# Routing in three blocks, the slot block behind the residual, and the mask added by an accumulating DMA

## The diff under test

The routing block of a group is cut into three: the group scores at chunk 1, the experts at chunk 2, the weights at chunk 5 (3 in the last group). The rounding of the next x moves from chunks 2 and 3 to 3 and 4, that of a ctx tile from chunk 4 to 6 (one later in the first group), and the rounding leaves out its clamp to ±448. The position products move from chunk 5 to 7 and into bank 5, and the slot block goes behind `shift`; the down product `u` = 1 waits for it. The mask's loads, its two places in SBUF and the GpSimd addition go; GpSimd's queue issues one DMA a group that adds the row of DRAM to x in SBUF. Some waits and counts follow from this. The core of the diff:

```diff
         logit_ps = PS[2][0:2 * E, 0:G]
         score_ps = PS[3][:, 0:NT * E]
-        pos_ps = PS[3][:, 64:64 + NT * E].rearrange("p (t e) -> p t e", t=NT)
+        pos_ps = PS[5][:, 0:NT * E].rearrange("p (t e) -> p t e", t=NT)
...
                 first = isinstance(g, int) and g == 0
                 if front:
-                    if first:
-                        wait(sp, p_xm, 2)
                     wait(sp, st_out[1 - r], (g + r) * 16)
                     x_load(g + 1, 1 - r)
-                    wait(sp, p_xm, 2 * g + 2)
                     if first:
                         wait(sp, d_cq, 8)
-                    mask_load(g + 1)
                 if first:
...
             def add_mask(f, b):
-                pool.wait_ge(ld_mask, 16 * f + 16)
-                for j in range(NT):
-                    pool.wait_ge(a_v, 2 * f + j + 1)
-                    gp.tensor_tensor(xbuf[b][:, j, :], xbuf[b][:, j, :],
-                                     mask_first if isinstance(f, int) and f == 0 else mask_sb, ALU.add).then_inc(p_xm, 1)
+                pool.wait_ge(a_v, 2 * f + 2)
+                pool_carry(2 * f - 1)
+                row = rows(mask, f >> 2, 1).squeeze(0).partition_broadcast(P)
+                gp.dma_start(xbuf[b], row.unsqueeze(1).to_broadcast([P, NT, D]), accum_op=ALU.add).then_inc(p_xm, 16)
...
                     gp.tensor_tensor(rs2[:, j:j + 1], ve2[:, j:j + 1], expo[:, 0:1], ALU.pow).then_inc(p_rs, 1)
-            def fill_slots(g):
+            def fill_slots(g, front):
                 pool.wait_ge(d_route, g + 1)
-                pool_carry(g)
+                pool_carry(2 * g + (2 if front else 1))
                 for m in range(NT * TOPK):
...
                     add_mask(g + 1, 1 - r)
                     rstd2(g + 1)
-                fill_slots(g)
+                fill_slots(g, front)
...
             def fp8_round(v, scratch, dst):
-                ch.link(ve.tensor_scalar(v, v, FP8_MAX, -FP8_MAX, ALU.min, ALU.max))
                 ch.link(ve.tensor_scalar(scratch.bitcast(I32), v.bitcast(I32), EXPONENT_BITS, None, ALU.bitwise_and))
...
                 wait(dve, pe_xq, 2 * f)
+                wait(dve, d_q, 2 * f + j)
                 fp8_round(xn[j], scratch, xq[j]).then_inc(d_q, 1)
...
             for m in range(4):
                 dve.wait_ge(a_cv, m + 1)
+                wait(dve, d_cq, 2 * m)
                 fp8_round(ctx0[m], M_first, BIG[:, 2 * m * D:2 * (m + 1) * D]).then_inc(d_cq, 2)
...
                 for j in range(NT):
-                    dve.wait_ge(p_xm, 2 * f + j + 1)
+                    dve.wait_ge(p_xm, 16 * f + 16)
                     for h in range(2):
...
                 split_lo(n)
-            def route_picks(g):
+            def route_groups(g):
...
                     ch.do(ve.max_index(g_idx[:, j, :], g_top[:, j, :], ga[:, j, :]))
                 ch.sync()
+            def route_experts():
+                q = sc[:, :, :].rearrange("p t (g i) -> p (t g) i", i=EPG)
                 ch.link(ve.tensor_copy(g_idf[:, :, :], g_idx[:, :, :]))
...
                     ch.do(ve.max_index(e_idx[:, j, :], e_top[:, j, :], masked[:, j, :]))
                 ch.sync()
+            def route_weights():
                 ch.link(ve.tensor_copy(e_idf[:, :, :], e_idx[:, :, 0:TOPK]))
...
                     ve.tensor_tensor(h32[ic % 2], gup, bank[:, 0:G], ALU.mult).then_inc(d_h, 1)
                     if ic == 1:
-                        route_picks(g)
-                    if front and ic - first in (2, 3):
-                        x_round(g + 1, ic - first - 2, M_main)
-                    if ctx and ic - first == 4:
+                        route_groups(g)
+                    if ic == 2:
+                        route_experts()
+                    if ic == (5 if front else 3):
+                        route_weights()
+                    if front and ic - first in (3, 4):
+                        x_round(g + 1, ic - first - 3, M_main)
+                    if ctx and ic - first == 6:
                         ctx_round(g, 2 * g + 9, 1, 2 * g + 10)
-                    if ic == 6:
+                    if ic == 6 and not front:
                         route_slots(g)
                     dve.wait_ge(a_hh, n + 1)
                     ve.tensor_tensor(hT[1][:, ic, :], h32[ic % 2], hT[0][:, ic, :], ALU.subtract).then_inc(d_hl, 1)
                 if front:
                     residual(g + 1, 1 - r)
                     shift(g + 1)
+                    route_slots(g)
                 if first:
...
                 wait(pe, a_lg, f)
-                wait(pe, d_route, f)
+                wait(pe, a_sc, f)
                 for j in range(NT):
...
                                             start=True, stop=True)
                         ins.then_inc(pe_lt, 1)
-                    if ic == 5:
+                    if front and ic == 6:
+                        xq_transpose(g + 1)
+                    if ic == (KS - 1 if front else 5):
                         pe.wait_ge(d_picks, g + 1)
-                        pe.wait_ge(a_sc, g + 1)
+                        wait(pe, d_out, 4 * g)
                         wait(pe, d_route, g)
                         te.matmul(pos_ps[:, 0, :], tri[:, :], picks[:, 0, :], start=True, stop=False)
                         te.matmul(pos_ps[:, 0, :], ones[:, :], cumb[:, :], start=False, stop=True)
                         te.matmul(pos_ps[:, 1, :], tri[:, :], picks[:, 1, :], start=True, stop=False)
                         te.matmul(pos_ps[:, 1, :], ones[:, :], picks[:, 0, :], start=False, stop=False)
                         te.matmul(pos_ps[:, 1, :], ones[:, :], cumb[:, :], start=False, stop=True).then_inc(pe_pos, 1)
-                    if front and ic == 6:
-                        xq_transpose(g + 1)
                 if front:
                     cross(g + 1)
                 pe.wait_ge(d_hl, 8 * g + 7)
                 for u in range(4):
                     j, h = u // 2, u % 2
                     wait(pe, d_out, 4 * g + (u - 1 if u > 1 else 0))
+                    if u == 1:
+                        pe.wait_ge(d_route, g + 1)
                     if front and u in (2, 3):
```

More of the change, by code:

```diff
@@ L151, in moe_kernel @@
         ctx_ring = [BIG[:, 16384 + 2048 * s:16384 + 2048 * (s + 1)].bitcast(F32) for s in range(2)]
-        mask_sb = BIG[:, 20480:22528].bitcast(F32)
-        mask_first = X[:, 3 * D:4 * D]
         M_main = BIG[:, 22528:24576].bitcast(F32)
@@ L192, in moe_kernel @@
         ld_x = [sem(f"ld_x{b}") for b in range(2)]
-        ld_mask = sem("ld_mask")
         ld_ctx = [sem(f"ld_ctx{b}") for b in range(2)]
@@ L320, in ctx_load @@
                 sp.dma_start(ctx_ring[slot], rows(ctx_in, t * P, P)).then_inc(ld_ctx[slot], 16)
-            def mask_load(f):
-                sp.dma_start(mask_first if isinstance(f, int) and f == 0 else mask_sb, rows(mask, f >> 2, 1).squeeze(0).partition_broadcast(P)).then_inc(ld_mask, 16)
             for c in range(XCHUNKS):
@@ L334, in _ @@
             x_load(0, 0)
-            mask_load(0)
             for c in range(XCHUNKS, XCHUNKS + CCHUNKS):
@@ L406, in _ @@
             sp.wait_ge(pe_xa, 4 * GROUPS)
-            sp.wait_ge(p_xm, 2 * GROUPS)
             for m in range(6):
@@ L548, in _ @@
             pool.wait_ge(pe_xt, 4 * GROUPS)
-            gather(0, 0, SLOT_STEPS + 1, GROUPS)
-            gather(1, 1, SLOT_STEPS + 2, GROUPS + 1)
+            gather(0, 0, SLOT_STEPS + 1, 2 * GROUPS)
+            gather(1, 1, SLOT_STEPS + 2, 2 * GROUPS + 1)
             for b in range(2):
@@ L556, in expert @@
                 if more:
-                    steps, carries = e * 2 + (SLOT_STEPS + 2), e * 4 + (GROUPS + 2)
+                    steps, carries = e * 2 + (SLOT_STEPS + 2), e * 4 + (2 * GROUPS + 2)
                     pool.wait_ge(x_xt, e * 3 + 3)
@@ L564, in expert @@
                     steps = SLOT_STEPS + 2 + 2 * (E - 2) + (e - (E - 2))
-                    carries = 4 * (E - 2) + GROUPS + 2 + 2 * (e - (E - 2))
+                    carries = 4 * (E - 2) + 2 * GROUPS + 2 + 2 * (e - (E - 2))
                 if b == 1:
@@ L1416, in _ @@
             expert(E - 1, 1, more=False)
-GROUP_STEPS = 62
+GROUP_STEPS = 58
 def kernel(**inputs):
```

## What the kernel has to compute

```python
# 4096 tokens of width 1024, in 4 batches of 1024; ctx_2048 holds one 1024 x 1024 matrix for each batch
def cross(ln_x, ctx, mask):                 # "mask" is a bias row of each batch: 4 x 1 x 1024
    dq = lambda v: fp8_e4m3(clip(v * 448 / amax(v), -448, 448)) / (448 / amax(v))   # amax of the whole tensor
    return einsum('bmk,bkn->bmn', dq(ln_x), dq(ctx)) + mask

def router(h):                              # 32 experts in 8 groups of 4
    s = sigmoid(h @ router_w.T); sc = s + e_bias
    keep = top3_groups(sum_of_top2_in_each_group(sc))
    idx = top4(where(keep, sc, 0)); w = 2.5 * s[idx] / sum(s[idx])
    return idx, w                           # an expert takes its first 160 tokens, in their order

x = x + cross(layernorm(x), ctx_2048, mask)
h = layernorm(x)
x = x + experts(h, *router(h)) + (silu(h @ sh_gate.T) * (h @ sh_up.T)) @ sh_down.T
```

## Baseline

| what | before |
|---|---|
| median of 3 executions | 2236.72 us (2235.83 to 2240.79) |
| executions one by one | 2235.83, 2236.72, 2240.79 us |
| span of the profiled execution | 2236.8 us, at a mean granted clock of 0.976 |
| busy: PE / DVE / ACT / POOL | 1972.2 / 1559.3 / 923.2 / 532.0 us |
| share of the chain that ended last: PE / DVE / issue | 71% / 17% / 9% |
| GpSimd's mask addition (L471), 30 instructions | 69.9 us, mean 2349 ns |
| slot block of one group (L1036 to L1056 on DVE) | 649.10 to 651.36 us |
| loads of the mask, 512 KB each | 15, median 5.7 us to landing |

### Its profile

How to read it: one execution, slowest core, us unless ns; L and a number is a source line. 1 busy time by engine, 2 the same in 40 slices (tenths; PEclk the granted TensorE clock), 3 DMA queues, 4 the chain that set the end, 5 groups by cost and what they waited for, 6 DMA issues and landing times.

```text
span 2236.8 us, 48554 instructions
## 1 busy us (share of the span) xinstructions
PE 1972.2 (88%) x19344; PEld 1618.5 (72%) x19344; DVE 1559.3 (70%) x2701; ACT 923.2 (41%) x1327; POOL 532.0 (24%) x560
## 2 busy tenths in 40 slices
PE   0016999999999999999999999979999999999997
PEld 0004576676667667667666766869999999999997
DVE  8998875675586576567546545458878888787884
ACT  4323321221221222122112121237777778777774
POOL 1011102112121210211212121124334343433432
PEclk9997999999999999999999999989999999999998
DMA  7734312112201211211110110379999999999993
GB/s 288 304 127 170 95 57 76 48 48 77 86 29 60 84 39 58 76 49 47 67 67 20 48 67 29 123 229 328 325 338 320 337 323 330 335 321 341 321 333 83
DMA packets 142356, 363.55 MB, mean 163 GB/s; under 512 B 18128, under 2 KB 18160, under 8 KB 142224
## 3 DMA queue, kind: packets, MB, share of 16 engines
q1 hardware_dynamic: 124656, 319.53, 40.5%
q0 software_dynamic: 16384, 42.03, 8.4%
q10 hardware_dynamic: 1184, 0.15, 0.0%
HBM read 306.37 MB, written 55.35 MB: 162 GB/s over the span
## 4 chain that ended last, share of the span: by engine, by line
PE 71%; DVE 17%; issue 9%; ACT 1%; POOL 1%; DMA 1%; ACTq 0%; SPq 0%; DVEq 0%; POOLq 0%
PE ps L1211 37%; PE ps L1222 13%; PE ps L1402 9%; PE ps L1249 4%; PE ps L1372 2%; DVE st L842 2%; PE ps L1351 2%; DVE amax L828 2%; DVE expo L241 1%; PE ps L1276 1%; PE ps L1294 1%; DVE W L925 1%; DVE SG L1081 1%; POOL slots L486 1%; DVE SG L1086 1%
## 5 line engine op out<-in xcount | busy, mean ns | idle before, releaser
L1211 PE MATMUL ps<-XT,W 128*128 128x256 f16 (+1 forms) x12288 | 1142.5, 255 | 59.0 <-DVE SG L1086 52.4
L1211 PEld LDWEIGHTS ps<-XT,W 128*128 128x128 f16 x12288 | 1031.8, 99 | 157.6 <-DVE SG L1086 58.5
L1149 DVE SCALAR_TENSOR_TENSOR W<-BIG,W 128x2048 f16<-128x2048 f32 x192 | 434.9, 2291 | 1.4 <-issue 1.4
L740 ACT ACTIVATE W<-BIG 128x2048 f16<-128x2048 f32 x192 | 365.1, 1904 | 0.0
L1222 PE MATMUL ps<-W,HH 128*128 128x512 f16 x1536 | 339.2, 379 | 1.7 <-DVE W L925 1.7
L1222 PEld LDWEIGHTS ps<-W,HH 128*128 128x128 f16 x1536 | 150.2, 98 | 176.3 <-DVE W L925 2.2
L1402 PE MATMUL ps<-HH,W 128*128 128x160 f16 x3072 | 217.9, 233 | 0.0
L241 POOL TENSOR_TENSOR expo<-expo 128x1 f32<-128x1 f32 x142 | 99.8, 703 | 485.9 <-ACT X L776 374.8
L1402 PEld LDWEIGHTS ps<-HH,W 128*128 128x128 f16 x3072 | 213.4, 98 | 0.2 <-DVE HH L1178 0.2
L687 ACT ACTIVATE HH<-SG 128x256 f16<-128x256 f32 x128 | 53.3, 417 | 379.7 <-DVE SG L1086 378.8
L1081 DVE SCALAR_TENSOR_TENSOR SG<-ps,SG 128x256 f32<-128x256 f32 x128 | 53.8, 421 | 212.2 <-ACT SG L682 212.2
(11 more groups left out here) (156 smaller groups left out, 2057.8 us busy)
## 6 DMA issues: line engine op xcount, KB each, us to landing
BIG<-in_w_gate SPq DMA_DIRECT2D x64, 1024.0 KB, 10.4
BIG<-in_w_up SPq DMA_DIRECT2D x64, 1024.0 KB
BIG<-in_w_down SPq DMA_DIRECT2D x64, 1024.0 KB
X<-in_x SPq DMA_DIRECT2D x16, 1024.0 KB, 5.0
xn_rows<-FR SPq DMA_DIRECT2D x32, 512.0 KB
out_rows<-X SPq DMA_DIRECT2D x32, 512.0 KB
W<-in_x SPq DMA_DIRECT2D x6, 2048.0 KB, 8.9
W<-in_ctx_in SPq DMA_DIRECT2D x6, 2048.0 KB, 7.8
```

What stands on the lines that cost most here:

```text
L740: ac.activation(dst, stage, ACT.Copy, scale=W_SCALE).then_inc(x_hi, 1)
L1149: ve.scalar_tensor_tensor(out=lo[cut], in0=src, scalar=W_SCALE, in1=hi[cut], op0=ALU.mult, op1=ALU.subtract).then_inc(x_lo, 1)
L1211: ins = te.matmul(out_ps, a[:, k, cols], b[:, k, :], start=n == 0, stop=n == len(steps) - 1)
```

## A guess before measuring

The prediction took TensorE to set the pace in the 16 groups, waiting there only for VectorE. Its terms, 47 + 5 + 4 - 10 = 46 us won, gave 2191 us, with a range of 2180 to 2212 us.

## Measured

Change in run time: -2.9%.

The changed kernel takes 2173.12 us (median of 4 executions, 2172.84 to 2173.77), against 2237.3 us of the kernel before (4 executions): a ratio of 0.9713, with a 95% interval of 0.9700 to 0.9727. The profiled execution has a span of 2171.7 us at a mean granted clock of 0.987.

The account below looks back on a forecast made before the run.

Parts of the forecast that it names:

- the 47.4 us of listed waits: In the 16 groups, TensorE's 24 listed waits for VectorE, 47.4 us, were all counted as won.
- The cost that was deducted: Slot block behind `shift` delays the down product that waits for it: 0.7 us in 14 or 15 groups, 10 us.
- The first group was forecast to win 4 us: First group, not in the listed waits, routes in the same way as the others: some 4 us won.
- The prologue was forecast to win 5 us: Prologue: ctx rounding's clamp on the chain that ended last, 1.15 us for each of four pieces, about 5 us won.
- The rival: Groups: accumulating DMA late or its issue holds GpSimd and VectorE; 5 us more in 15 groups, 2266 us; slower: 0.08.

## Afterwards

### Why the prediction was right in its direction and wrong in its size

**Main cause.** In each of the 14 full groups TensorE stood for about 3.3 us (2.85 to 3.29 by the list of waits) between chunk 3 and chunk 4, because VectorE did 11.2 us of routing before it read the bank that chunk 4 needs; in 9 of the groups the granted clock then fell to half. All of that is gone: a group takes 75.66 us instead of 79.73, which is 57.0 of the 65.1 us between the two profiled spans. Two things had to come together for the wait, the block in one piece and GpSimd's mask addition, which stretched it by 4.15 us (two additions of 2.34 and 2.13 us that otherwise take 0.16 each). Each half of the change removes one of them, and one is enough: with the DMA alone the kernel took 2163.6 us and a group 75.18 us; with the routing alone 2188.8 us and 75.72 us. Without the stalls the block in one piece takes 7.1 us and costs no wait, since TensorE runs one more chunk before it needs the bank; it fits with about 0.7 us to spare.

The stalls come with GpSimd's addition: an addition of one element a partition took 2.34 us on VectorE while GpSimd's of 2.33 us ran, and with the mask added by the DMA it took 0.16 us. The Trainium skill, page "SBUF — State Buffer", section "Who interferes with whom", says that a VectorE instruction with two inputs in SBUF contends with a GpSimd instruction that reads SBUF, and that their shared port is an exclusive lock; this trace agrees, with 2.34 us for an instruction with two such inputs that otherwise takes 0.16, though no run here tests the port apart from the addition.

**The step that failed: the 47.4 us of listed waits were taken for all that the groups could win.** With the routing put back into the full change a group has no wait and takes 74.96 us; against 79.73 that is 4.77 us, or 66.8 us in 14 groups, 19 us more than the list held. Most of that is the clock. Behind the wait, 96 products take 10.65 us at full clock; in the nine groups in which the clock fell they took 12.01 to 13.47 us, 15.3 us more in all, and the slow products count as busy time. That nine such groups are only 1.0 us longer than the other five (80.08 against 79.10 us) is because the slow chunks leave no room for the two short waits that the other five have, 0.8 us a group. With the clamp alone left out those short waits are gone, and the same wait is followed by 12.1 to 13.5 us of products in 6 of 14 groups and by 10.65 in the other 8. The remaining 4 us are waiting that the list cuts short: an undisturbed chunk starts 5.24 us after the one before it, chunk 4 started 8.26 to 8.70 us after chunk 3, and the differences add up to 47.2 us for the 14 long waits, of which the list holds 44.9, and to 4.1 us for the short ones, of which it holds 2.4.

**The cost that was deducted was right, but it was the price of a part that was not needed.** The second down product now waits for the slot block, and 0.7 us in each of 14 or 15 groups was forecast for that; the trace lists 7.5 us in 14 groups, and the group with the routing put back is 0.70 us shorter. But the prediction counted the cut of the routing among the causes of the gain. Beside the DMA the cut buys nothing and costs 19.5 us: the full change with the routing put back took 2153.58 us against 2173.12.

**The first group was forecast to win 4 us and lost 4.7.** The forecast let it gain like the others, since it routes in the same way. With the routing put back it takes 83.6 us instead of 94.2, so the move costs it 10.6 us. There the roundings come one chunk later still, and VectorE also splits weights. The timeline of the changed kernel shows TensorE waiting for the second rounding of x, for the residual, and for weights that are split behind the slot block:

```profile
230.44 1.03 PE L1227 MATMUL ps<-identb,FR 128*128 128x128 bf16 x8 [4.46 <-DVE FR L868]
...
244.09 5.11 PE L1244 MATMUL ps<-BIG,FR 128*128 128x512 bf16 x16 [2.75 <-DVE X L922]
...
258.26 8.27 PE L1217 MATMUL ps<-W,HH 128*128 128x512 f16 x24 [3.88 <-DVE W L910]
```

All waits of TensorE listed in this group come to 12.7 us, against 6.4 with the routing put back, and its mean granted clock is 0.93 against 0.98. Which of the moved pieces costs how much was not tested apart.

**The prologue was forecast to win 5 us, for the clamps, and won 9.7.** Leaving out the clamp alone brought 6.4 us there, since two roundings of x lie on the path too; the DMA alone brought 3.2 us, the stall of GpSimd's addition that sat in the same stretch and was not looked for. These shares are good to 1 or 2 us: kernels with the same prologue differ by up to 1.6 us in it (194.6 and 192.9 us).

Against the forecast the full groups won 66.8 us instead of 47 and gave back 9.8 instead of 10, the prologue won 9.7 instead of 5, the first group lost 4.7 instead of winning 4, and 3.1 us came unforecast: 65.1 us between the profiled spans. That the total is off by 18 us and not by more is luck, since the first group's miss hid part of the others.

**The rival did not come.** It was that the DMA lands late, or that its issue holds VectorE, 5 us in each of 15 groups. The DMA lands in 8.2 us, and in the group shown it was there some 20 us before the residual (issued at 598.76 us, landed 9.5 us later, read at 628.89 us). From 200 to 1400 us no wait of VectorE for it is listed. Its issue (1.33 us) lengthened no VectorE instruction of the changed kernel by more than about 0.1 us.

The 3.1 us of the last group and the experts were not forecast. All other kernels, that without the clamp among them, lie between 827.9 and 829.4 us there, and only the profile of before at 831.7: every part of the kernel before stands in one of those others, so no single part of the change explains it, and where it comes from stays open.

### What to carry to other kernels

When several edits aim at one wait, find out what each does alone: here the DMA or the cut removed it, and together they paid the cost of the cut for nothing. A total of listed waits need not be what their removal brings: here 47.4 us were listed and 66.8 won, mostly because products at half clock count as busy. The better price is the distance from the start of one piece of work to the next, against the same piece undisturbed; the trace of before held it already, with 5.24 us for an undisturbed chunk, 8.7 us over the wait and up to 8.1 us for the slow chunk behind it. And when an instruction of a few elements takes microseconds in a row, look at what the other engine ran in that moment, before moving the work around it.

### What the hardware showed that was not expected

A wait of TensorE of 2.8 to 3.3 us, with full-speed work before it, was followed by a granted clock of 0.50 (1.2 instead of 2.4 GHz) in 9 of 14 groups of the kernel before and in 6 of 14 without the clamp, and by no fall in the others, though the listed waits look alike. In the changed kernel, with no wait above 0.6 us in these groups, the mean granted clock from 300 to 1300 us was 1.00, against 0.98 before. The Trainium skill, page "TensorE: Matmul & The Clock Gate", section "HAM oscillation — how this bites in real kernels", describes waits between bursts of products after which the clock is back at half; the trace agrees for these groups. What decides between a fall and none after waits this alike stays open.

A DMA that adds a row of 4 KB to 1 MB in SBUF, spread over 128 partitions, cost its issuing engine 1.33 us and landed in 8.2 us, where GpSimd's own addition of the same data took 4.66 us and held up VectorE.
